# Graph attention: the bases of the picks and the exponentials move from SBUF to PSUM

## The edit

`base_p` now holds one column per pair of tiles instead of one per tile (both tiles of a pair have the same base). Every 24 iterations VectorE copies the next 24 iterations' 96 bases from SBUF to one of two places in PSUM bank 7, and the pick comparison reads its bases there, over 256 edges per base instead of 128. ScalarE writes the exponentials to bank 7 instead of over the scores in SBUF, at one of two places by turns, and the message product reads them there. All sizes of the results are as before.

```diff
+BASE_TURNS = 24
-    base_p = carve(TILES)
+    base_p = carve(PAIRS)
...
-        base_v = base_p.rearrange("p (r u) -> p r u", u=2)
         for at, n, first, slope in RUNS:
-            last = pool.iota(base_v[:, at:at + n, :], pattern=[[slope, n], [0, 2]], base=first, channel_multiplier=1, ...)
+            last = pool.iota(base_p[:, at:at + n], pattern=[[slope, n]], base=first, channel_multiplier=1, ...)
...
-                nc.scalar.activation(score[:, a % 2, :, :], score[:, a % 2, :, :], ACT.Exp).then_inc(exp_made, 1)
+                nc.scalar.activation(exp_ps(a), score[:, a % 2, :, :], ACT.Exp).then_inc(exp_made, 1)
...
+    def exp_ps(a):
+        at = P + 8 * BASE_TURNS + a % 2 * 8 * HEADS
+        return banks[:, 7, at:at + 8 * HEADS].rearrange("p (t h) -> p t h", h=HEADS)
...
+        edge = Chain(dve, att_vec)
+
         def picks(a):
...
-            v.tensor_tensor(pick[:, a % 2, :].rearrange("p (t e) -> p t e", e=P), att_buf(a).rearrange("p (t e) -> p t e", e=P), base_p[:, t].unsqueeze(2).broadcast_to([P, 8, P]), ALU.is_equal).then_inc(pick_made, 1)
+            at = P + 4 * (a % (2 * BASE_TURNS))
+            if a % BASE_TURNS == 0:
+                upto = min(PAIRS, 4 * (a + BASE_TURNS))
+                edge(v.tensor_copy(banks[:, 7, at:at + upto - 4 * a], base_p[:, 4 * a:upto]))
+            base_ps = banks[:, 7, at:at + 4]
+            v.tensor_tensor(pick[:, a % 2, :].rearrange("p (r e) -> p r e", r=4), att_buf(a).rearrange("p (r e) -> p r e", r=4), base_ps.unsqueeze(2).broadcast_to([P, 4, 2 * P]), ALU.is_equal).then_inc(pick_made, 1)
             v.tensor_tensor(put[:, a % 2, :, :], iota_ps.unsqueeze(1).broadcast_to([P, 8, P]), rel[:, t].unsqueeze(2).broadcast_to([P, 8, P]), ALU.is_equal).then_inc(pick_made, 1)
-
-        edge = Chain(dve, att_vec)
...
-                s4 = score[:, a % 2, :, :].unsqueeze(3).broadcast_to([P, 8, HEADS, DH])
+                s4 = exp_ps(a).unsqueeze(3).broadcast_to([P, 8, HEADS, DH])
```

More of the change, by code:

```diff
@@ L1481, in run_pool @@
         pool.wait_ge(steps_done, 1)
-        base_v = base_p.rearrange("p (r u) -> p r u", u=2)
         for at, n, first, slope in RUNS:
-            last = pool.iota(base_v[:, at:at + n, :], pattern=[[slope, n], [0, 2]], base=first, channel_multiplier=1, allow_small_or_imprecise_dtypes=True)
+            last = pool.iota(base_p[:, at:at + n], pattern=[[slope, n]], base=first, channel_multiplier=1, allow_small_or_imprecise_dtypes=True)
         last.then_inc(att_tables, 1)
```

## The computation

```python
x = layernorm(x + L0(x, edge_weight, src, dst))      # 10 propagation steps
Qh = (x @ WQ + bQ).reshape(n, H, D)                  # H = 8 heads of D = 8
Kh = (x @ WK + bK).reshape(n, H, D)
Vh = (x @ WV + bV).reshape(n, H, D)
Eh = (edge_attr @ WE + bE).reshape(-1, H, D)
score = Kh[src] * Qh[dst] * inv_sqrt_d * Eh
score = exp(clip(score.sum(-1, keepdims=True), -5.0, 5.0))
wV = segment_sum(Vh[src] * score, dst, num_segments=n)
x = layernorm(x + wV.reshape(n, H * D))
```

## Where the time went without the edit

| | |
|---|---|
| time of the profiled execution | 11653.73 us |
| its span | 11651.8 us |
| PE busy, whole span | 9150.7 us (79%) |
| DVE busy, whole span | 5470.1 us (47%) |
| ACT busy, whole span | 693.4 us (6%) |
| POOL busy, whole span | 8418.2 us (72%) |
| line 1478, gathers of the ten steps | 5880, mean 956 ns |
| line 1893, the picks | 196, mean 1226 ns |
| line 1952, the messages (9th to 12th ms) | 183, mean 681 ns |
| chain that ended last | POOL 64%, issue 21%, PE 11%, DVE 2% |

### Profiler output for the unedited kernel

How to read it: one execution, slowest core, us unless ns; L and a number is a source line. 1 busy time by engine, 2 the same in 40 slices (tenths; PEclk the granted TensorE clock), 3 DMA queues, 4 the chain that set the end, 5 groups by cost and what they waited for, 6 DMA issues and landing times.

```text
span 11651.8 us, 138426 instructions
## 1 busy us (share of the span) xinstructions
PE 9150.7 (79%) x48612; PEld 5544.7 (48%) x48612; DVE 5470.1 (47%) x16349; ACT 693.4 (6%) x2111; POOL 8418.2 (72%) x8640
## 2 busy tenths in 40 slices
PE   6999905777777777777777777777777778988988
PEld 6999902333333333333333333333333356766766
DVE  8888802433433434334343343343434445555555
ACT  2333300000000000000000000000000010000000
POOL 3657777777777777777777777777777747777777
PEclk5555558989989999899898998998989955556555
DMA  9994317999999999999999999999999945554544
GB/s 397 393 406 158 115 23 287 389 336 384 379 329 385 355 355 383 326 386 369 338 384 325 383 380 328 386 354 357 384 325 381 365 127 135 135 134 135 135 131 117
DMA packets 1628611, 3464.33 MB, mean 297 GB/s; under 512 B 726352, under 2 KB 742131, under 8 KB 1627910
## 3 DMA queue, kind: packets, MB, share of 16 engines
q1 hardware_dynamic: 1155718, 2953.47, 68.6%
q0 software_dynamic: 285376, 296.48, 9.7%
q10 hardware_dynamic: 186816, 205.43, 5.2%
HBM read 3157.69 MB, written 296.72 MB: 296 GB/s over the span
## 4 chain that ended last, share of the span: by engine, by line
POOL 64%; issue 21%; PE 11%; DVE 2%; DMA 1%; ACT 0%; DVEq 0%; POOLq 0%; SPq 0%; ACTq 0%
POOL arena L1478 48%; POOL arena L1493 14%; PE banks L1989 7%; PE banks L1990 3%; POOL dense L1465 2%; DVE arena L1708 1%; PE banks L2068 1%; DMA arena<-node_rows,src_idx 0%; DMA dense<-arena 0%; ACT arena L1530 0%; DVE arena L1725 0%; DVE arena L1724 0%; DMA x_sb<-in_edge_weight_dram 0%; DMA node_rows<-arena 0%; DVE arena L1781 0%
## 5 line engine op out<-in xcount | busy, mean ns | idle before, releaser
L1478 POOL DMA_INDIRECT arena<-node_rows,src_idx x5880 | 5620.9, 956 | 1933.5 <-issue 1788.5
L2021 PE MATMUL banks<-arena,u_sb 128*64 128x512 f32 (+1 forms) x9800 | 2409.7, 627 | 380.9 <-DMA arena<-dense 380.3
L2021 PE MATMUL banks<-arena 128*64 128x512 f32 (+1 forms) x9800 | 2404.2, 628 | 0.0
L2040 PE MATMUL banks<-arena 128*64 128x128 f32 x11760 | 957.5, 300 | 1700.7 <-DMA arena<-node_rows,src_idx 1694.3
L1796 DVE TENSOR_TENSOR arena<-banks,arena 128x104 f32<-128x104 f32 (+20 forms) x1030 | 260.5, 258 | 4193.5 <-PE banks L2040 4151.8
L1493 POOL DMA_INDIRECT arena<-kv_rows,src_idx x1568 | 1636.5, 1044 | 589.2 <-issue 477.5
L1781 DVE TENSOR_SCALAR arena<-banks,rel,w_tab 128x128 f32<-128x128 f32 x5880 | 1963.7, 403 | 166.1 <-DVE arena L1811 51.9
L2040 PEld LDWEIGHTS banks<-arena 128*64 128x64 f32 x11760 | 719.3, 147 | 2077.6 <-issue 2063.9
L2021 PEld LDWEIGHTS banks<-arena,u_sb 128*64 128x64 f32 x9800 | 881.1, 148 | 1546.2 <-issue 1390.8
L2021 PEld LDWEIGHTS banks<-arena 128*64 128x64 f32 x9800 | 894.2, 149 | 1148.2 <-issue 1113.7
L1989 PE MATMUL banks<-arena 128*128 128x98 f32 x3136 | 1140.1, 467 | 79.1 <-ACT arena L1530 78.9
(11 more groups left out here) (177 smaller groups left out, 5710.9 us busy)
## 6 DMA issues: line engine op xcount, KB each, us to landing
arena<-dense SPq DMA_DIRECT2D x3920, 512.0 KB
arena<-dense SPq DMA_DIRECT2D x980, 448.0 KB
dense<-blank SPq DMA_DIRECT2D x4, 50176.0 KB, 401.7
arena<-in_dst_dram SPq DMA_DIRECT2D x195, 512.0 KB
arena<-node_rows,src_idx POOLq DMA_INDIRECT x5880
arena<-in_edge_attr_dram SPq DMA_DIRECT2D x195, 256.0 KB
dense<-blank SPq DMA_DIRECT2D x1, 43904.0 KB, 381.0
arena<-key_rows ACTq DMA_DIRECT2D x21, 1792.0 KB
```

The lines of the kernel that those rows point to most:

```text
L1478: gp.indirect_dma_start(out=rows_in[:, n % ROWS, s, :], out_offset=None, in_=node_rows[k % 2], in_offset=bass.IndirectOffsetOnAxis(ap=src_ ...
L2021: last = mm(banks[h * D:(h + 1) * D, nth % 2, 0:c], u_of[k % 2][:, j * D:(j + 1) * D], ring[:, u % SLOTS, h * 512:h * 512 + c], start=m % ...
L2040: last = mm(win[h * D:(h + 1) * D, o:o + P], rows_in[:, n % ROWS, s, :], hot[:, n % 2, s, :], start=s < 2, stop=s >= TPI - 2, tile_positio ...
```

## Measured

Change in run time: -1.2%.

The changed kernel took 11504.4 us (median of 6 runs, 11498.2 to 11513.6), beside 11642.3 us (6 runs, 11636.8 to 11654.1) for the kernel before: a ratio of 0.988, 95% interval 0.9868 to 0.9893, or 125 to 154 us less. The prediction was 11524 us, with a range of 11495 to 11585 us.

What follows compares the result with a forecast made beforehand. The prediction took GpSimd's gathers to bound the attention part: 11644 us, less 132 for gathers no longer stretched, plus 12 for TensorE at the low clock, gave 11524 us, 8 times in 10 between 11495 and 11585.

Steps and rivals of the forecast that it cites:

- The gathers set the pace: Attention part: GpSimd issues eight gathers per iteration, 10.76 us, idling only in issue; a longer gather instruction lengthens the kernel.
- The number of SBUF operands is what differs: Pick against put comparison: a gather starting in the pick takes 1.83 us, not 0.96; the put has an operand in PSUM.
- The size of the gain: Attention gathers: mean 1044 ns against 960 undisturbed, 84 ns times 1568 gathers, 132 us off the kernel.
- The term for TensorE: Attention part: TensorE's 9.6 us per iteration fits 10.1 us on average, low-clock iterations may hold up the rest; 12 us off the gain.
- VectorE's own costs: Attention part: durations hardly move (pick 1226 ns, put 1217); nine copies of bases, some 0.3 us each, cost 3 us in idle time.

## Looking back

### Why the prediction was right

**The main cause.** While VectorE executes an instruction that reads two operands from SBUF, a GpSimd gather instruction that starts during it lasts until 0.83 us after that instruction's end, instead of its own 0.96 us. In the attention part GpSimd issues its gathers back to back, 0.30 us apart, so each of these stops went straight into the kernel's time. The pick comparison (1.23 us) and the message product (0.68 us) were such instructions once per iteration. With one operand of each in PSUM the mean gather fell from 1044 to 959 ns; 1568 gathers gave 133.3 us of GpSimd's time, and the attention part, from its first gather to the end, became 133.0 us shorter. The kernel went from 11642 to 11504 us.

**"The gathers set the pace": right.** From its first gather on, GpSimd waited only for its own issue before the change, about 0.30 us ahead of each gather; after it there came 11 waits for messages, 3.3 us in all. Each change of its busy time showed in the attention part almost to the microsecond: 133.3 and 133.0 us for the change, 18.7 and 19.0 with only the exponentials back in SBUF, 93.0 and 93.4 with only the bases back, 77.9 and 78.0 with the put comparison given two SBUF operands.

**"The number of SBUF operands is what differs": right.** The prediction read it from one iteration, in which a gather that began during the pick took 1.83 us instead of 0.96 and ended while the put comparison, one operand of which lay in PSUM, was running. It called the number of SBUF operands the difference between the two; they also differ in that one operand of the pick is int32 and written by a DMA, which it passed over. The test that could have sunk it was to turn the two comparisons round. With the pick's bases in PSUM and the put's numbers taken from SBUF, gathers that met a pick were stretched by 0.1 us in all and those that met a put by 75.3 us. The put's operands are both float32 and no DMA wrote them, so neither the type nor the writer of the pick's operand is needed for the stop. Nor was it the comparison's new shape that removed it, since in that shape with the bases in SBUF the attention part still took 93.4 us more.

The Trainium skill states this on its page "SBUF — State Buffer", section "Who interferes with whom": a VectorE instruction with two SBUF inputs contends with a GpSimd instruction that reads SBUF, because its second input comes through the read interface that the two engines share. The gathers read their indices from SBUF, and the runs agree. The same section reports, from an earlier probe, that a `tensor_tensor` did not stall DMAs issued by GpSimd, and infers that making descriptors needs the writing interface, which `tensor_tensor` leaves free. Here the measurement decides: of 1568 gathers issued by GpSimd before the change, 243 were stretched by a `tensor_tensor` with two SBUF inputs, and ended 0.83 us after it did. No run here changes what the gather reads, so that its index read is the cause is argued, not shown.

**The size of the gain: 132 us expected, 133 found.** It was the difference of two rows, 1044 ns on average against 0.96 us undisturbed, times all gathers. That needs no theory of which VectorE instruction costs what. The trace splits it into 119.9 us for picks and 13.1 us for message products. It also counts as gained 3.7 us of stretch beside the layer norms that were there before and remain; taking 0.96 us for the undisturbed gather, where the median is 0.957, made up for that.

**The term for TensorE: too large.** The prediction took off 12 us because TensorE, busy 9.6 us of an iteration, was to fit into 10.1 us only on average. In the trace after, GpSimd waited 11 times for a message, 3.3 us in all. With the bias matmul left out TensorE was busy 339 us of 500 instead of 460, and the attention part took 2009.1 us against 2006.6: no gain. What made room, by the way the kernel is built, is that gathers may run up to four iterations ahead: in an iteration in which TensorE was late they went on, and only 11 times did GpSimd have to stop for a buffer. VectorE still waited 80.7 us for gathered rows, so it was more often the gathers that were late. The granted clock did not change with the faster pace: over the attention part it was a mix of both levels, 0.58 before and 0.58 after. This term is the larger part of the 20 us by which the forecast of 11524 us was too high. The other 8 us I put down to differences between runs: in the two traces the attention part begins at 9512.2 us before and at 9501.5 after, with the same code ahead of it but for a smaller table of bases.

**VectorE's own costs: right.** The pick took 1221 ns instead of 1226, the message product 677 instead of 681, ScalarE's exponential 228 instead of 256 ns into PSUM, and the nine copies of bases 0.26 us each (0.18 us for the short one), after waits in which VectorE had been idle.

**What stays open.** One effect at a time was mispriced: the bases alone brought back 93 us and not the 120 that the trace before puts on them, and the put comparison cost 78 us where a gather every 1.26 us, met evenly, would give 116. The two effects alone add up to 93 + 19 = 112 us, not 133. The number of stopped gathers hardly differs, their mean stop does: 179 by 0.67 us at the picks before the change, 171 by 0.53 us with the bases alone back, 166 by 0.46 us at the puts. As each ends 0.83 us after the VectorE instruction, how long it is stopped depends on where in a gather's 1.26 us that instruction begins, and that is not even: VectorE itself is released by TensorE and by gathers. Which of these releases sets the phase wasn't tried, and the comparison's old shape wasn't run with the exponentials alone moved.

### What to carry to other kernels

Where GpSimd issues DMAs back to back and sets the pace, look at the spread of its instructions and not only at the mean: a median of 957 ns and a maximum of 2003 ns say that something stops it, and the timeline says which VectorE instruction ends a fixed time before each long one. Here moving one small operand of such an instruction to PSUM removed the stop at no cost to VectorE, and the gain can be read off beforehand as the mean minus the undisturbed duration, times the number of instructions. Ask next how near the next limit is: here TensorE is busy 460 of 500 us at the new pace, and VectorE's waits for gathers fell from 364 to 81 us. What a still faster gather would gain wasn't run; I expect less than from this change.

### What the runs showed of the hardware that was not expected

- The stop is sharp. A gather takes 0.96 us, and when it is stopped it ends 0.83 us after the VectorE instruction does, with a scatter of 2 ns over 74 message products (with the exponentials back in SBUF) and over 166 puts (with their numbers in SBUF). From 0.96 - 0.83 I estimate that it is held about 0.13 us into its work, and gathers that started in the last 0.13 us of such an instruction were indeed not stretched.
- Who comes first decides. In the four traces with such instructions in every iteration, the 37 gathers that began up to 0.13 us ahead of a pick, put or message product with two SBUF operands were not stretched, nor were those that began up to 0.036 us into it; from 0.040 us on each was, if the instruction had 0.14 us or more to go. With the bases back in SBUF (`arena` lies there), two picks, and the gathers that start 0.045 and 0.036 us into them:

```profile
10242.40 1.23 DVE L1900 TENSOR_TENSOR arena<-arena 128x1024 f32<-128x1024 int32 x1 [2.32 <-PE banks L2119]
10242.45 2.01 POOL L1493 DMA_INDIRECT arena<-kv_rows,src_idx  x1 [0.30 <-issue]
...
10812.63 1.29 DVE L1900 TENSOR_TENSOR arena<-arena 128x1024 f32<-128x1024 int32 x1 [2.24 <-PE banks L2119]
10812.67 0.96 POOL L1493 DMA_INDIRECT arena<-kv_rows,src_idx  x1 [0.30 <-issue]
```

- VectorE pays too when the gather comes first, but little. In the second case above the pick is the longer one, 1.29 us. In the same four traces 15 gathers began between 0.010 us before and 0.036 us after the start of such an instruction, and each time that instruction lasted 0.02 to 0.07 us longer than its median; no other pick, put or message product in them was more than 0.015 us longer. Before the change that makes four instructions and 0.2 us in all. In the kernel after, no gather, pick, put or message product was longer at these offsets: its picks have a median of 1221 ns and a maximum of 1223.
- The stopping follows the number of SBUF operands across three operations, a comparison with int32 input, a comparison of float32 and a multiplication. A layer norm's subtraction and products, which the change left alone, still stretch 11 gathers by 4.1 us in all.
